# Expert layer: 39 tiles of 256 slots become 31 of 256 and 9 of 128, the small ones in plain fp32

**Trace summary.** How to read it: one execution, slowest core, us unless ns; L and a number is a source line. 1 busy time by engine, 2 the same in 40 slices (tenths; PEclk the granted TensorE clock), 3 DMA queues, 4 the chain that set the end, 5 groups by cost and what they waited for, 6 DMA issues and landing times. The chain is left out here.

```text
span 2370.9 us, 38550 instructions
## 1 busy us (share of the span) xinstructions
PE 2057.0 (87%) x12313; PEld 1677.4 (71%) x12314; DVE 1923.4 (81%) x2562; ACT 1434.0 (60%) x2550; POOL 1156.5 (49%) x752
## 2 busy tenths in 40 slices
PE   7999999999787878787878787665999999999995
PEld 5888788888444555555555555454999999999995
DVE  6666665666689999999999999995888888888883
ACT  7444554435447675767676767543776666666762
POOL 0110110100177979797979797971134344344342
PEclk9999999999896989998999899676999999999997
DMA  9010101111212222222222323231666766666663
GB/s 299 29 45 27 44 18 44 44 36 62 93 69 85 94 103 94 103 94 103 90 107 84 112 80 109 92 141 68 245 197 204 243 201 210 235 200 219 224 203 91
DMA packets 109119, 287.04 MB, mean 121 GB/s; under 512 B 20854, under 2 KB 85510, under 8 KB 90150
## 3 DMA queue, kind: packets, MB, share of 16 engines
q1 hardware_dynamic: 94726, 267.19, 31.7%
q0 software_dynamic: 14304, 18.75, 4.3%
HBM read 239.41 MB, written 50.69 MB: 122 GB/s over the span
## 5 line engine op out<-in xcount | busy, mean ns | idle before, releaser
L1425 POOL TENSOR_TENSOR m_work<-m_ux,m_bb 128x1024 f32<-128x1024 f32 x256 | 603.8, 2372 | 75.7 <-DVE m_hh L1820 66.4
L1637 ACT ACTIVATE m_da<-m_dl,m_A 128x512 f32<-128x512 f32 (+1 forms) x512 | 332.1, 681 | 193.6 <-DVE m_hh L1820 192.3
L2293 PE MATMUL e_h<-e_xTh,e_w1h 128*128 128x256 f32 x1248 | 354.0, 284 | 7.6 <-DVE e_xTl L2229 5.0
L2293 PE MATMUL e_h<-e_xTl,e_w1h 128*128 128x256 f32 x1248 | 349.9, 280 | 0.0
L2293 PE MATMUL e_h<-e_xTh,e_w1l 128*128 128x256 f32 x1248 | 349.7, 280 | 0.0
L1830 DVE TENSOR_TENSOR m_work<-m_hh,m_cb 128x1024 f32<-128x1024 f32 x256 | 312.8, 1222 | 40.2 <-PE m_cb L1949 19.3
L1975 PEld LDWEIGHTS m_y<-m_ident,m_work 128*128 128x128 f32 x2048 | 288.8, 162 | 56.4 <-issue 39.6
L1975 PE MATMUL m_y<-m_ident,m_work 128*128 128x128 f32 x2048 | 322.8, 310 | 1.2 <-DVE m_work L1830 1.2
L1820 DVE TENSOR_TENSOR_SCAN m_hh<-m_da,m_carry,m_work 128x1024 f32<-128x1024 f32 x128 | 300.0, 2344 | 6.3 <-ACT m_work L1648 6.3
L1820 DVE TENSOR_TENSOR_SCAN m_hh<-m_da,m_work 128x1024 f32<-128x1024 f32 x128 | 292.2, 2283 | 8.7 <-ACT m_carry L1658 8.7
L2189 ACT ACTIVATE e_sg<-e_h,e_b 128x256 f32<-128x256 f32 x312 | 146.2, 469 | 201.8 <-PE e_h L2293 201.7
(11 more groups left out here) (352 smaller groups left out, 4900.5 us busy)
## 6 DMA issues: line engine op xcount, KB each, us to landing
m_bb<-scratch_bT SPq DMA_DIRECT2D x64, 1024.0 KB, 4.8
m_first<-in_w SPq DMA_DIRECT2D x20, 2048.0 KB, 8.5
e_w<-in_w SPq DMA_DIRECT2D x19, 2048.0 KB, 8.5
m_first<-in_w SPq DMA_DIRECT2D x20, 1024.0 KB, 10.8
e_w<-in_w SPq DMA_DIRECT2D x19, 1024.0 KB, 11.2
scratch_rec<-empty SPq DMA_DIRECT2D x39, 260.0 KB, 8.1
e_xg<-scratch_rec SPq DMA_DIRECT2D x39, 260.0 KB, 2.8
e_b<-in_b SPq DMA_DIRECT2D x39, 128.0 KB, 3.0
```

The lines of the kernel that those rows point to most:

```text
L1425: pool.tensor_tensor(bx[:, u % NB], ux[:, cols], slot.to_broadcast([P, HALF, T]), ALU.mult).then_inc(s_bx, 1)
L1637: act.activation(da[u % NA][:, i, i:T], dl[q % 2][:, e, i:T], ACT.Exp, scale=A[:, at:at + 1]).then_inc(s_exp, 1)
L2293: last = mm(hbank[m % HR][:, j], w[i][:, k, cols], x[i][:, k], start=(p == 0 and k == 0 and j == 0), stop=(p == 2 and k == KD - 1 and j == 1),
```

**Timings so far.**

| what | value |
|---|---|
| median of 3 runs | 2372.28 us (2368.66 to 2373.38) |
| the profiled execution's own time | 2372.69 us |
| its span | 2370.9 us, granted TensorE clock 0.917 of full |
| busy: TensorE / VectorE / ScalarE / GpSimd | 2057.0 / 1923.4 / 1434.0 / 1156.5 us |
| expert stage | about 1640 to 2355 us of the span |
| out copy issued | 2355.51 us |

**Reference program.**

```python
gate_logits = jnp.einsum('bsd,de->bse', x, gate_w) + gate_b
weights, indices = jax.lax.top_k(gate_logits, TOP_K)          # 2 of 8
weights = jax.nn.softmax(weights, axis=-1)
h = jnp.einsum('bsd,edh->ebsh', x, w1) + b1[:, None, None, :] # 256 -> 2 x 1024
xh, gh = jnp.split(h, 2, axis=-1)
act = jax.nn.silu(gh) * xh
out_e = jnp.einsum('ebsf,efd->ebsd', act, w2) + b2[:, None, None, :]  # 1024 -> 256
...
return jnp.sum(sel * weights[..., None], axis=2)
```

**Change tried.** The plan counts units of 128 slots. Each expert takes as many tiles of 256 as its units fill whole, as long as 31 are not used up; what is left goes to tiles of 128 at the end. The numbers are fixed: UNITS = 71, NBIG = 31, NSM = 9, NT = 40. The tiles of 256 run as before. A tile of 128 has no split: the weights as loaded and one copy of the rows go into plain fp32 products, and the activations too; its second product runs three blocks behind its first, out of a ring of five. Its w1 is loaded when the first products of the tile two before are done, its w2 when the second ones are. It has one scatter. The plan has 13 more VectorE steps.

```diff
-NT = (NTOK * TOPK + NE * (S - 1)) // S
-NSLOT = NT * S
+UNITS = (NTOK * TOPK + NE * (P - 1)) // P
+NBIG = (UNITS - NE - 1) // 2
+NSM = UNITS - 2 * NBIG
+NT = NBIG + NSM
+SM0 = NBIG * S
+NSLOT = SM0 + NSM * P
...
-D_STEPS = 3 + 6 + 1 + NE + 15
+D_STEPS = 3 + 6 + 1 + NE + 28
...
+        LAG, RING = 3, 5
+        xs = [sb(f"xs{i}", [P, KD, P]) for i in range(2)]
+        acs = sb("acs", [P, RING, P])
...
         def weigh(pool, t):
...
             if t >= 1:
-                pool.wait_ge(y_out[1 - i], 16 * NS * ((t - 1) // 2 + 1))
-            for s in range(NS):
+                pool.wait_ge(y_out[1 - i], landed(t + 1))
+            for s in range(n):
                 pool.indirect_dma_start(...).then_inc(y_out[i], 16)
...
+            def load_small(t):
+
+                i = t % 2
+                load_rows(t, i)
+                load_b2(t - 2, i)
+                load_b1(t, i)
+                e = sp.value_load(tex[0:1, t:t + 1], min_val=0, max_val=NE - 1)
+                if t < NBIG + 2:
+                    sp.wait_ge(s_wl, t * SPLITS + SPLITS)
+                else:
+                    sp.wait_ge(s_h, (t - 1) * KF + H0)
+                sp.dma_start(w1[i][:], dram["w1"][bass.ds(e * P, P), :, :]).then_inc(w_in[i], 16)
+                if t >= NBIG + 2:
+                    sp.wait_ge(s_out, (t - 1 - NBIG) * KF)
+                sp.dma_start(w2[i][:], dram["w2"][bass.ds(e * P, P), :, :]).then_inc(w2_in[i], 16)
...
+            def small_rows(t):          # ScalarE
+                i = t % 2
+                act.wait_ge(s_turn, t + (X0 + 1))
+                act.wait_ge(s_h, t * KF + (H0 - KF))
+                act.activation(xs[i][:], turned[i][:, :, 0:P], ACT.Copy).then_inc(s_xT, 1)
...
+            def small_out(t):           # VectorE
+                i = t % 2
+                dve.wait_ge(s_out, (t - NBIG + 1) * KF)
+                dve.wait_ge(b2_in[i], 16 * (t // 2 + 1))
+                dve.wait_ge(s_place, t + 1)
+                dve.tensor_tensor(yo[i][:, 0], obank[i][:, 0], b2[i][:], ALU.add).then_inc(s_y, 1)
...
+            def small_first(t, m):      # TensorE
+                i = t % 2
+                pe.wait_ge(s_ac, t * KF + (AC0 + m + 1 - HR))
+                for j in range(2):
+                    cols = slice(j * FF + m * P, j * FF + (m + 1) * P)
+                    for k in range(KD):
+                        last = mm(hbank[m % HR][:, j, 0:P], w1[i][:, k, cols], xs[i][:, k], start=(k + j == 0),
+                                  stop=(k == KD - 1 and j == 1), skip_group_check=True)
+                last.then_inc(s_h, 1)
+
+            def small_second(b):
+                t, m = NBIG + b // KF, b % KF
+                i = t % 2
+                if m == 0:
+                    pe.wait_ge(s_y, t + (Y0 - 1))
+                    pe.wait_ge(w2_in[i], 16 * ((t - NBIG) // 2 + 1))
+                pe.wait_ge(s_ac, t * KF + (AC0 + m + 1))
+                mm(obank[i][:, 0], acs[:, b % RING], w2[i][:, m], start=(m == 0), stop=(m == KF - 1)).then_inc(s_out, 1)
+
+            def small(t):
+                i = t % 2
+                pe.wait_ge(s_xT, t + 1)
+                k = (t - NBIG) // 2
+                pe.wait_ge(w_in[i], 32 * (NBIG // 2 + (1 - i)) + 16 * (k + 1))
+                for m in range(KF):
+                    small_first(t, m)
+                    if t == NBIG:
+                        second(NBIG - 1, 0, m)
+                    if (t - NBIG) * KF + m >= LAG:
+                        small_second((t - NBIG) * KF + m - LAG)
+                    if m == TURN_AT and t + 1 < NT:
+                        turn(t + 1, (t + 1) // 2, (t + 1) % 2, 1)
```

More of the change, by code:

```diff
@@ L59 @@
 S = 256
-NT = (NTOK * TOPK + NE * (S - 1)) // S
-assert NT % 2 == 1
-NSLOT = NT * S
-TMAX = NTOK // S
+UNITS = (NTOK * TOPK + NE * (P - 1)) // P
+NBIG = (UNITS - NE - 1) // 2
+NSM = UNITS - 2 * NBIG
+NT = NBIG + NSM
+assert NBIG % 2 == 1 and S == 2 * P and NSM >= NE
+SM0 = NBIG * S
+NSLOT = SM0 + NSM * P
+UMAX = NTOK // P
+NFILL = -(-NSLOT // S)
 EXT = 4
@@ L305, in _ @@
                           empty[:, :, 0:D]).then_inc(zero_out, 16)
-            for t in range(NT):
-                sp_.dma_start(dram["rec"][t * S:(t + 1) * S, :].rearrange("(s p) d -> p s d", p=P),
-                              empty[:]).then_inc(zero_out, 16)
+            for t in range(NFILL):
+                n = min(S, NSLOT - t * S)
+                sp_.dma_start(dram["rec"][t * S:t * S + n, :].rearrange("(s p) d -> p s d", p=P),
+                              empty[:, 0:n // P]).then_inc(zero_out, 16)
             sp_.wait_ge(s_wj, 1)
@@ L1175, in mamba @@
         upper, ones = (part([P, P // 2]).bitcast(BF16) for _ in range(2))
-        onesrow, io_e, io_m, io_t = part([P, NPICK]), part([P, NE]), part([P, TMAX]), part([1, NT])
-        tot, incl, cmp = part([P, NE, NPICK]), part([P, NE, NPICK]), part([P, NE, TMAX])
-        nt, tend, base, dstf = part([P, NE]), part([P, NE]), part([P, NE]), part([P, NPICK])
+        onesrow, io_e, io_m, io_t = part([P, NPICK]), part([P, NE]), part([P, UMAX]), part([1, NBIG])
+        tot, incl, cmp = part([P, NE, NPICK]), part([P, NE, NPICK]), part([P, NE, UMAX])
+        units, bigs, ends, smalls, send = part([P, NE]), part([P, NE]), part([P, 1 + NE]), part([P, NE]), part([P, NE])
+        over_at, jump, base, dstf = part([P, NE]), part([P, NE]), part([P, NE]), part([P, NPICK])
+        late = part([P, NPICK, NE])
         before, cmpt, texf, tex = part([P, NPICK, NE]), part([1, NT, NE]), part([1, NT]), part([1, NT], I32)
@@ L1729, in _ @@
             dve.wait_ge(s_d, done[0])
[L1731 to L1735, removed]
+            step(dve.memset(ends[:, 0:1], 0.0), False)
+            step(dve.tensor_tensor(cmp, over(io_m, NE), incl[:, :, NPICK - 1:NPICK].to_broadcast([P, NE, UMAX]), ALU.is_lt))
+            step(dve.tensor_reduce(units, cmp, AX_X, ALU.add), False)
+            step(dve.tensor_reduce(bigs, cmp.rearrange("p e (m two) -> p e m two", two=2)[:, :, :, 1], AX_X, ALU.add))
+            step(dve.tensor_tensor_scan(ends[:, 1:1 + NE], onesrow[:, 0:NE], bigs, 0.0, ALU.mult, ALU.add))
+            step(dve.tensor_scalar(ends[:, 1:1 + NE], ends[:, 1:1 + NE], float(NBIG), None, ALU.min))
+            step(dve.tensor_tensor(bigs, ends[:, 1:1 + NE], ends[:, 0:NE], ALU.subtract), False)
+            step(dve.tensor_scalar(base, ends[:, 0:NE], float(S), None, ALU.mult))
+            step(dve.scalar_tensor_tensor(out=smalls, in0=bigs, scalar=-2.0, in1=units, op0=ALU.mult, op1=ALU.add), False)
+            step(dve.tensor_scalar(over_at, bigs, float(S), None, ALU.mult))
+            step(dve.tensor_tensor_scan(send, onesrow[:, 0:NE], smalls, 0.0, ALU.mult, ALU.add))
+            step(dve.tensor_tensor(jump, send, smalls, ALU.subtract))
+            step(dve.tensor_scalar(jump, jump, float(P), float(SM0), ALU.mult, ALU.add))
+            step(dve.scalar_tensor_tensor(out=jump, in0=ends[:, 1:1 + NE], scalar=-float(S), in1=jump, op0=ALU.mult, op1=ALU.add))
             step(dve.tensor_tensor(incl, incl, tot, ALU.subtract))
@@ L1738, in _ @@
                                    incl.rearrange("p e a -> p a e"), ALU.add))
+            step(dve.tensor_tensor(late, before, over(over_at, NPICK), ALU.is_ge), False)
             step(dve.tensor_tensor(before, before, over(base, NPICK), ALU.add))
+            step(dve.tensor_tensor(late, late, over(jump, NPICK), ALU.mult))
+            step(dve.tensor_tensor(before, before, late, ALU.add))
             step(dve.tensor_tensor(before, before, oh, ALU.mult))
@@ L1742, in _ @@
             step(dve.tensor_copy(dst[:], dstf))
-            step(dve.tensor_tensor(cmpt, io_t.rearrange("p (t o) -> p t o", o=1).to_broadcast([1, NT, NE]),
-                                   over(tend[0:1, :], NT), ALU.is_ge))
+            step(dve.tensor_tensor(cmpt[:, 0:NBIG], io_t.rearrange("p (t o) -> p t o", o=1).to_broadcast([1, NBIG, NE]),
+                                   over(ends[0:1, 1:1 + NE], NBIG), ALU.is_ge), False)
+            step(dve.tensor_tensor(cmpt[:, NBIG:NT], io_t[:, 0:NSM].rearrange("p (t o) -> p t o", o=1).to_broadcast([1, NSM, NE]),
+                                   over(send[0:1, :], NSM), ALU.is_ge))
             step(dve.tensor_reduce(texf, cmpt, AX_X, ALU.add))
@@ L2028, in experts @@
         tex_in, s_id = sem("tex_in"), sem("id")
-        texb_in, s_texf, s_place, s_share, s_w, s_yw = (sem("texb_in"), sem("texf"), sem("place"), sem("share"), sem("w"),
-                                                        sem("yw"))
+        s_place, s_share, s_yw = sem("place"), sem("share"), sem("yw")
         w_in = [sem(f"w_in{i}") for i in range(2)]
+        w2_in, s_out = [sem(f"w2_in{i}") for i in range(2)], sem("out")
         x_in = [sem(f"x_in{i}") for i in range(2)]
@@ L2049, in tiles @@
             tile(0, 0, 0, True)
-            with eng.Fori(0, NT // 2 - 1) as g:
+            with eng.Fori(0, NBIG // 2 - 1) as g:
                 tile(g * 2 + 1, g, 1, True)
```

(128 more changed lines are left out.)

18 lines of the change are left out of this document (9 added, 9 removed).

**Outcome.** Run time went down by 1.5%.

The changed kernel takes 2335.13 us (median of 4 runs, 2332.68 to 2338.50), beside 2372.83 us for the kernel before on the same chip: 37.7 us less, ratio 0.9845 with a 95% interval of 0.9826 to 0.9863.

What follows compares the result with a forecast made beforehand. TensorE was taken to set the pace where the change acts, with small tiles held to 12 us by load and scatter loops. The sum was 2372 - 33 - 2 + 3 = 2340 us; predicted 2341, range 2329 to 2362.

Steps and rivals of the forecast that it cites:

- A big tile costs 17.6 us and eight are 141: Expert stage, TensorE: a tile of 256 slots has 148 passes, 17.6 us; eight such tiles less save 141 us.
- A small tile has 11.2 us of TensorE's work: Expert stage: plain fp32 products and two transposes take 11.2 us in a tile of 128, 101 us for nine.
- The loop of the weight loads and that of the scatters make it 12 us a tile, all through: Small tiles: two formerly hidden loops, about 11.5 and close to 12 us, set 12 us a tile; saving 33 us.
- The load's loop: Small tiles' first weights: 2 to 3 us until requested, 8.7 us to landing, about 11.5 us together.
- The lone scatter: Small tiles: one scatter-add alone takes 7 to 8 us; with 4 us of GpSimd's own work, close to 12.
- the 108 taken: Expert stage: nine small tiles at 12 us each, 108 us in all.
- a limit lies close by: Small tiles: loops of about 11.5 and close to 12 us lie near TensorE's 11.2 us of work.
- The end gives 2 us back: Kernel's end: one scatter fewer saves about 2 us.
- 13 more VectorE steps cost 3 us, all on the path: Slot plan before the scan: 13 more small VectorE steps add 3 us if all lie on the path.
- Strongest way to the other side: Small tiles: weights and scatters make 16 us a tile, TensorE partly at 1.2 GHz; 2382 us; slower by over 0.2%: 0.06.

**Why the prediction was right, and where it was not.**

The changed kernel took 2335.13 us; 2341 had been predicted, with a range of 2329 to 2362, and faster with 0.88. The gain was 37.7 us where the predicted sum had 32 (it adds up to 2340).

The main cause of the outcome is TensorE's work in the expert stage. From the transposes of tile 31 (tiles count from 0; in the changed kernel it is the first small one) to TensorE's end the kernel before takes 155.9 us for eight tiles of 256 slots, the changed one 121.9 us for nine of 128: 34.0 of the 36.2 us between the two profiled spans. A small tile takes 10.82 us where TensorE does not wait, a big one 17.2 to 18.1. That this work sets the time was tried from both sides: with half of the small tiles' first products left out the stretch was 9.5 us shorter, and with 3.57 us more of TensorE's work in each of them 23.9 us longer.

- *A big tile costs 17.6 us and eight are 141.* Right: in the kernel before, the seven gaps between transposes that lie in these tiles average 17.5.
- *A small tile has 11.2 us of TensorE's work, priced by plain fp32 products elsewhere in the kernel.* Nearly right: 10.82. The row used for the products of 128 columns had 117.5 ns a record, here it is 111. The price rests on plain fp32: with three passes of fp32r (the type of the big tiles' split parts) in its place, also 128 columns wide, a pass took 111 ns as well, a small tile 14.39 us, and the kernel 2352.77 us. At this width three passes cost 333 ns and plain fp32 222, while at 256 columns a pass takes 113 to 119 and plain fp32 430. Why a pass of half the columns is hardly cheaper is not shown, as no run changed the weights' width. The Trainium skill, page "TensorE: Matmul & The Clock Gate", section "LDWEIGHTS (loading the stationary operand)", puts a weight load at its columns / 1.2 ns, by which 128 columns are an estimated 107 ns. The 111 ns for either kind agree with such a load as the floor. The Trainium skill, page "FP8 and Floating Point Precision", section "TensorE Precision Notes", gives true FP32 four passes. At 256 columns the trace has 430 ns, nearly four passes of 113 to 119; at 128 it has 222 ns, two passes of 111, and there the measurement decides.
- *The loop of the weight loads and that of the scatters make it 12 us a tile, all through.* This is the step that failed. Behind the start of the fourth small tile nothing waits. The load's loop had been put at 11.5 us, 2 to 3 to the request and 8.7 to landing; it took 2.2 and 7.9, and in the last four tiles the weights landed 1.1 to 1.3 us before their first use. The loops cost 8.2 us once, in the third small tile and at the start of the fourth, of which 5.9 us are waits and 1.7 us the 1.2 GHz clock behind the longest. The chain is: a scatter issued beside 3 MB of weights is through only after some 10 us; GpSimd makes the next shares behind it, SyncE requests rows behind the shares, and weights behind the rows. With places and shares of their own for the small tiles the stretch took 113.7 us without any wait, and the kernel 2330.20 us beside 2339.59. The lone scatter, put at 7 to 8 us, was wrong at both ends: with only one scatter sent for each of the last two big tiles it took 9.6 us beside that burst, against 10.1 for the second of two, and a small tile's scatter took 6 to 7 us later on. The sum hid the miss, by luck: 97.4 + 8.2 = 105.6 us for nine tiles against the 108 taken.
- That a limit lies close by was right. With half of a small tile's first product left out, TensorE has work for 7.3 us a tile, but the gaps only fell to 9.8 us on average, with a wait for weights in seven tiles. The DMA engines were 0.98 busy there, at 349 GB/s, so this limit can be the amount of data as well as the loop of requests that had been predicted; no run separates the two.
- *The end gives 2 us back.* Mis-sized: it gave 5.2. Not only one scatter fell away; before, the last pair also stood 1.9 us behind the pair of the tile ahead, whose rows GpSimd got only 4.3 us before the last ones (2338.76 and 2343.07); now 6.4 us lie between (2305.45 and 2311.84), and half as many rows.
- *13 more VectorE steps cost 3 us, all on the path.* Right: 3.2 us, from the plan's first changed step to the first scan.
- Three terms were not in the sum. The start of the expert stage took 3.3 us longer: SyncE now waits for both copies of the tile table, tile 1's weights are requested 5.5 instead of 4.2 us behind the first transposes and split from 18.6 instead of 15.8, and TensorE's wait there is 5.1 instead of 2.5 us. The wait for both copies as its cause was argued from the traces, not tried. The scan stage took 3.3 us longer in the changed kernel, and 3.0 to 4.1 longer in all seven traces of it and its variants than in the one trace of the kernel before; open. The big tiles took 5.0 us less, mostly since their slower pace began seven tiles later; why is open too. Together the three are 1.6 us; that they nearly cancel is luck, as each alone is 3 to 5 us.
- *Strongest way to the other side: 16 us a tile and the lower clock.* It was seen in part: 15.3 and 14.5 us, for two tiles only, with the lower clock for some 3.5 us behind the longest wait.

**What to carry to other kernels.**

When tiles are halved to save padding, price the half tile by measured records of its own width, not by columns: with 128x128 weights an fp32r pass of 128 columns cost 111 ns and one of 256 columns 113 to 119, while a plain fp32 product fell from 430 to 222 ns. So the split into three passes lost its advantage and plain fp32 became the cheaper form. A shorter tile halves the time that every hidden loop has; look less at the average of each loop than at the first tiles behind the seam, where the old tiles' large transfers and the new tiles' short deadlines meet. It also halves the time that the same weights have to come in: at 324 GB/s the DMA engines were 0.92 busy behind the small tiles, and with a third of TensorE's work in a tile left out the tile took only 1 us less. When small chores (a row load, a bias) stand ahead of a large load on one queue, ask what gates the first of them.

**What was not expected of the hardware.**

- A scatter-add of 128 rows was through 9.6 us after its issue beside 3 MB of weights, and 10.1 us for the second of two, so the number of scatters hardly counted.
- A record of 128 columns took 111 ns both in plain fp32 and in fp32r.
- 2.5 us without work were followed by some 3.5 us at the 1.2 GHz clock, after which it was at 2.4 GHz again; waits of 1.6 and 1.8 us were not followed by blocks of such length. The length of a wait did not decide it alone: 2.1 us were followed by the lower clock in the kernel with half of the first product left out, and not in the repeat of the changed kernel.
- The DMA engines held 324 to 329 GB/s for 40 to 70 us, 0.92 to 0.94 busy, without a wait of TensorE; at 349 GB/s and 0.98 busy TensorE did wait.
